# A Perceiver-style decoder on eight cores: keys loaded in four signalled groups, their parts saved as each is made, and another order of the first loads

## The chip, the cores and the metric

One Trainium2 chip; the same program runs on 8 cores, each with its own data. The time is the device time of the slowest core, in microseconds (us).

## The reference, cut to what matters

Two layers act on x (2 batches, 128 rows, 128 features); a context of 2048 rows a batch is attended twice.

```
x = x + xattn0(layernorm(x), context, mask0)        # one head of 128: softmax(q k^T / sqrt(128)) v, then Wo
x = x + read_write(layernorm(x))                    # causal products of rows with a decay
x = x + moe(layernorm(x))                           # 8 experts, the top 2 of a row
x = x + xattn1(layernorm(x), context, mask1, g)     # 16 heads of 8: softmax(q k^T / sqrt(8) + mask) * g, times v, then wo
x = x + self_attention(layernorm(x))                # causal, one head
x = x + soft_mixture(layernorm(x))                  # 16 experts of 64 slots
```

The change touches what comes before the 16 heads of `xattn1`: the first cross attention, and the keys of the second, k = context @ wk + bk, of 2048 rows.

## The kernel before

**Split.** A batch is shared by 4 cores. Each computes everything for all 128 rows up to the last layer, of whose output it makes 32 columns. The engines run programs of their own (SP: loads and stores; TensorE; VectorE; ScalarE; GpSimd), each in the order in which it is written, and wait for one another by named semaphores.

**Loads.** SP issues them all, on one queue. First `start` (the identity and x, 128 KB) and `first` (weights of the first attention, 403 KB), then the turned context `ctx_t` and `mask0` in two halves each, 512 KB a piece (L249 to L254); then `ctx_r` (1024 KB), `se` (512 KB), `second` (868 KB), `third` (708 KB), `mask1` and `g_t` (1024 KB each).

**First attention.** The key projection is folded into the query: TensorE multiplies the weights (L890), the normalised rows (L898) and then makes scores against `ctx_t`, four quarters of 512 columns (L906). VectorE widens the integer mask to 0 or 1e9 (L576) and adds it to a quarter of scores while it takes the minimum (L584, a custom instruction). The last minimum gives the arguments of the exponentials (L594), which ScalarE makes for four quarters (L373). TensorE turns the weights (`transpose_first`, L925), they are copied to `p0_t` (L378, L614), and TensorE sums them with `ctx_r` (`weigh_context`, L932). The sum is copied (L632), multiplied with the folded value weights (L949) and gives x1 (L636). GpSimd takes the root in each normalisation (L310). Then come x2 (the causal product, L652) and x3 (the experts, L687), and from x3 the queries of the 16 heads, which ScalarE copies (L427).

**Keys of the second attention.** TensorE projects them in four quarters (`project_keys`, L911) into the banks of the scores that have been masked. Each float32 key is split into three bfloat16 parts whose sum it is, in halves of 1024 columns: ScalarE makes part 0 (`first_part`, L382), VectorE takes it from the key (`without_first`, L602), ScalarE makes part 1 (`second_part`, L386), and VectorE subtracts again, by 512 columns (`third_part`, L609). VectorE's third parts stand at four places between other work: (0, 0) ahead of the copy L632, (0, 1) behind it, (1, 0) in the normalisation of x1, (1, 1) behind the copy of its turned rows. The heads need the parts in other partitions, so the way leads over DRAM: SP waits for a half's third parts, saves its three parts (L267, 256 KB each), waits for all six saves, and loads them back as `keys`: for a group of heads and each of two tiles of partitions, three loads of parts 0 and 1 (L273) and one of part 2 (L275), in rows of 2 KB. There are two groups: heads 0 to 3 and heads 4 to 15. Behind these loads stand those of the last layer's weights (`wu`, `wd`, `bd`, `wg`).

**The heads' loop.** For head i TensorE makes the scores of head i + 2 (`scores`, L1027, 4 matmuls), turns the weights of head i (L1046) and sums values of the head pair before (L1065). VectorE masks the scores (L720), ScalarE makes the exponentials (L432). The scores wait for keys only at the first head of a group:

```
if i == 0:
    pe.wait_ge(s["keys_in0"], 16 * 2 * (PARTS + 1))
    pe.wait_ge(s["v_copied"], 4)
if i == FIRST_HEADS:
    pe.wait_ge(s["keys_in1"], 16 * 2 * (PARTS + 1))
```

`keep_busy` (L883) issues matmuls of ones whose result nobody reads, at places named in the table `BUSY`.

## Time and profile before

| | us |
|---|---|
| median of 3 runs | 164.08 (162.9 to 164.49) |
| the profiled execution, its own time | 163.63 |
| span of the slowest core (7) from first to last instruction | 161.4 |
| spans of the 8 cores | 156.6 to 161.4 |
| TensorE, VectorE, ScalarE, GpSimd busy on core 7 | 138.4, 110.9, 89.3, 54.8 |
| loaded from DRAM and stored, one core | 20.3 MB |

The time of a run is that of the slowest core, with the launch; the span is what the trace covers. PE is TensorE's matmul, PEld its weight load, DVE VectorE, ACT ScalarE, POOL GpSimd, SP the engine that issues the loads. SPq is the sequencer of SP while it issues. A float32 matmul stands as two records. The granted clock (PEclk) is a share of 2.4 GHz; its two levels are 2.4 and 1.2 GHz.

### The profile page before, as it was taken

Reading aid. Unit: us, or ns where it says so; the run is one execution under the profiler, and the core shown is the slowest. Engines: PE = TensorE matmul, PEld = TensorE weight load, DVE = VectorE, ACT = ScalarE, POOL = GpSimd, SP = SyncE. Lnnn points to the kernel's source line nnn. Section 1 sums busy time; section 2 is a strip of 40 time slices with the busy share of each in tenths; the row PEclk is TensorE's granted clock in tenths of the full one; section 3 lists DMA queues with packets and bytes.
Section 4 is the critical chain, followed back from the end, with each engine's and each line's share of the span. In section 5 each row is a group of like instructions: output and inputs, shape, how many; then the busy total and the mean of one; then the engine's idle time right before and its main releaser. Section 6 shows DMA issues by size and latency. Waiting matters only on the chain.

```text
span 161.4 us, 2872 instructions; the slowest of 8 cores (156.6 to 161.4 us)
## 1 busy us (share of the span) xinstructions
PE 138.4 (86%) x1088; PEld 94.2 (58%) x1088; DVE 110.9 (69%) x248; ACT 89.3 (55%) x147; POOL 54.8 (34%) x63
## 2 busy tenths in 40 slices
PE   7689797559689985199999999999998868999994
PEld 7543397448557853046666656666766757455553
DVE  1345568765665889057999999999664445798862
ACT  3440687817414769245887989898910312564340
POOL 5500000210119465333467676766694110000000
PEclk9969889995975599858999999999999997799997
DMA  7899998665899999799200000000796000000000
GB/s 134 170 374 294 324 339 311 220 196 132 181 147 160 137 173 131 224 408 335 93 0 4 0 0 0 6 2 0 154 236 138 0 0 0 0 0 4 0 2 4
DMA packets 5501, 20.31 MB, mean 126 GB/s; under 512 B 752, under 2 KB 1008, under 8 KB 4720
## 3 DMA queue, kind: packets, MB, share of 16 engines
q1 hardware_dynamic: 5488, 20.13, 50.1%
q8 instruction: 8, 0.13, 0.3%
q14 instruction: 5, 0.04, 0.1%
HBM read 18.54 MB, written 1.59 MB: 125 GB/s over the span
## 4 chain that ended last, share of the span: by engine, by line
PE 50%; DMA 22%; SPq 8%; DVE 7%; issue 6%; ACT 3%; POOL 1%; POOLq 0%; DVEq 0%
PE ps L1046 18%; DMA keys_space<-k_dram 13%; PE ps L1065 10%; DMA early<-in_mask 7%; SPq L273 5%; PE ps L1027 4%; PE ps L1161 4%; DMA k_dram<-saved 2%; PE ps L1143 2%; PE ps L1170 2%; PE ps L1138 2%; PE ps L1181 2%; SPq L275 1%; DVE lg L584 1%; PE ps L1212 1%
## 5 line engine op out<-in xcount | busy, mean ns | idle before, releaser
L346 POOL TENSOR_TENSOR weighted<-pc,g_t 128x512 f32<-128x512 f32 x30 | 37.8, 1280 | 27.6 <-ACT pc L441 27.6
L720 DVE CUSTOM_DVE_ANT_0 lg<-ps,mask 128x2048 f32<-128x2048 f32 x16 | 36.7, 2291 | 10.2 <-PE ps L1027 9.8
L1046 PE MATMUL ps<-start,lg 128*128 128x128 f32 x256 | 37.3, 294 | 0.9 <-ACT lg L432 0.9
L1046 PEld LDWEIGHTS ps<-start,lg 128*128 128x128 f32 x256 | 29.8, 149 | 13.6 <-issue 8.9
L432 ACT ACTIVATE lg<-lg,cols 128x2048 f32<-128x2048 f32 x16 | 32.1, 2007 | 8.5 <-DVE cols L720 8.5
L730 DVE TENSOR_TENSOR weighted<-ps,g_t 128x512 f32<-128x512 f32 x34 | 21.9, 684 | 3.5 <-PE ps L1046 3.5
L441 ACT ACTIVATE pc<-ps 128x512 f32<-128x512 f32 x30 | 16.3, 583 | 6.0 <-PE ps L1046 5.9
L310 POOL TENSOR_TENSOR rstd<-ve,minus_half 128x1 f32<-128x1 f32 x6 | 3.7, 613 | 43.5 <-DVE ve L535 43.5
L1065 PE MATMUL ps<-weighted,v 128*32 128x256 f32 x256 | 17.6, 400 | 0.0
L1027 PE MATMUL ps<-keys_space,queries 56*128 56x512 bf16 x64 | 11.1, 431 | 5.1 <-DMA keys_space<-k_dram 4.6
L883 PE MATMUL ps<-ones 128*128 128x128 f32 x80 | 14.0, 326 | 1.0 <-POOL ones L312 1.0
L883 PEld LDWEIGHTS ps<-ones 128*128 128x128 f32 x80 | 12.7, 239 | 1.8 <-POOL ones L312 1.0
L1065 PEld LDWEIGHTS ps<-weighted,v 128*32 128x32 f32 x256 | 7.1, 112 | 5.9 <-issue 2.6
L373 ACT ACTIVATE lg<-lg,cols 128x512 f32<-128x512 f32 x4 | 3.2, 803 | 7.6 <-DVE cols L594 7.6
L427 ACT ACTIVATE queries<-ps 128x512 bf16<-128x512 f32 (+2 forms) x5 | 2.6, 510 | 7.8 <-PE ps L1008 7.8
L1027 PEld LDWEIGHTS ps<-keys_space,queries 56*128 56x128 bf16 x64 | 1.9, 97 | 8.1 <-DMA keys_space<-k_dram 4.8
L502 ACT ACTIVATE weighted<-ps 128x256 f32<-128x256 f32 x8 | 3.1, 382 | 5.6 <-PE ps L1170 5.6
L878 PE MATMUL ps<-start,xn 128*128 128x128 f32 x6 | 2.0, 328 | 4.6 <-DVE xn L539 4.6
L906 PE MATMUL ps<-context,t 128*128 128x512 f32 x8 | 5.3, 822 | 0.5 <-DMA context<-in_ctx_t 0.5
L1008 PE MATMUL ps<-q_split,spread 32*128 32x128 bf16 x48 | 4.8, 303 | 0.5 <-DVE q_split L695 0.3
L1161 PE MATMUL ps<-context,lg 128*64 128x256 f32 x32 | 5.1, 395 | 0.0
L1008 PEld LDWEIGHTS ps<-q_split,spread 32*128 32x128 bf16 x48 | 4.0, 137 | 1.8 <-issue 1.1
(236 smaller groups left out, 211.3 us busy)
## 6 DMA issues: line engine op xcount, KB each, us to landing
keys_space<-k_dram SPq DMA_DIRECT2D x6, 384.0 KB
early<-in_wu SPq DMA_DIRECT2D x1, 2048.0 KB, 25.3
context<-in_wg SPq DMA_DIRECT2D x1, 2048.0 KB, 31.8
keys_space<-in_bgu SPq DMA_DIRECT2D x2, 1024.0 KB, 10.9
k_dram<-saved SPq DMA_DIRECT2D x6, 256.0 KB, 3.3
context<-in_ctx_t SPq DMA_DIRECT2D x2, 512.0 KB, 8.4
early<-in_mask SPq DMA_DIRECT2D x2, 512.0 KB, 9.8
context<-in_ctx_r SPq DMA_DIRECT2D x1, 1024.0 KB, 12.7
```

The costliest lines, as they stand in the source:

```text
L273: sp.dma_start(keys[row + DH + r:row + ROWS:PARTS, heads, :], by_head[tile, heads, 0:2].rearrange("h p d t -> (p d) h t")).then_inc(s[f"ke ...
L346: pool.tensor_tensor(weights[i // 2 % 2][:, 4 * q:4 * q + 4, i % 2, :], pc[:, n % COPIES, :].rearrange("p (c n) -> p c n", c=4), g_t[:, 4 ...
L432: act.activation(ring[i % 3], ring[i % 3], ACT.Exp, bias=mn[:, i % 3:i % 3 + 1], scale=-1.0, accum_out=den1[:, i:i + 1]).then_inc(s["exp_r ...
L441: act.activation(pc[:, n % COPIES, :], ps[:, BANK[i, q], :], ACT.Copy).then_inc(s["pt_copied"], 1)
L720: dve.tensor_tensor_reduce(ring[i % 3], ps[:, 0:4, :].rearrange("p a n -> p (a n)"), mask1[:, :], 1.0, FAR, ALU.add, ALU.min, mn[:, i % 3: ...
L730: dve.tensor_tensor(weights[i // 2 % 2][:, 4 * q:4 * q + 4, i % 2, :], ps[:, BANK[i, q], :].rearrange("p (c n) -> p c n", c=4), g_t[:, 4 * ...
L883: mm(ps[:, bank, 0:128], ones[:, :], ones[:, :], start=True, stop=True)
L1008: ins = mm(ps[:, QUERY_BANKS[n], j * N:(j + 1) * N], spread[rows, r, j, :], q_split[rows, r, :], start=(r == 0), stop=(r == PARTS - 1))
L1027: ins = mm(ps[:, 2 * tile + half, :], queries[rows, i, :], keys[rows, i, half * 512:(half + 1) * 512], start=True, stop=True)
L1046: ins = tp(ps[:, bank, n * 128:(n + 1) * 128], ring[i % 3][:, c * 128:(c + 1) * 128], ident)
L1065: ins = mm(ps[32 * j:32 * j + 32, VALUE_BANKS[g], 0:256], v[:, c, 32 * (i // 4):32 * (i // 4) + 32], weights[g % 2][:, c, :, :].rearrange( ...
L1161: ins = mm(ps[64 * j:64 * j + 64, bank + p % 2, 0:F1], slots_t[:, 2 * p + j, :], weight[:, 2 * p + j, :], start=True, stop=True)
```

## The change

- **Loads.** `start` now also holds the query fold's weights and three small columns (258 KB); then come `ctx_t` and `mask0` whole (1024 KB each), then `first` with the rest (273 KB), `ctx_r`, `second` ahead of `se`, and the others as before.
- **Mask.** VectorE widens the first quarter, ScalarE the other three (a Relu of 1e9 - 1e9 x mask), once the whole mask is in. The masked scores are as before.
- **Order of the first attention.** ScalarE makes part 0 of the first half between the second and the third exponential; the last copy of `p0_t` and that of the value fold go to VectorE, the product `wob` to GpSimd. TensorE makes the value fold behind two quarters of keys. Six idle-time matmuls of `keep_busy` are added ahead of the scores, and one is taken from the first row.
- **Keys' parts.** `without_first` works by quarters. The third parts stand one place later each. SP saves part 0 of both halves, then part 1, each when it is made; then part 2 of the first half, upon which it loads tile 0 of the first group, and the same for the second half and tile 1.
- **Groups.** `keys` comes in four groups of four heads with a semaphore each, 32 loads in place of 16. The bytes are the same.

```diff
-FIRST_HEADS = 4
+KEY_GROUPS = ((0, 1, 2, 3), (4, 5, 6, 7), (8, 9, 10, 11), (12, 13, 14, 15))
...
-BUSY = {"loads": 9, "gates": 2, "queries' rows": 5, "query parts": 3, "first exponentials": 2,
+BUSY = {"loads": 8, "context": 6, "gates": 2, "queries' rows": 5, "query parts": 3, "first exponentials": 2,
...
-START = (("ident", 128), ("x", D))
-FIRST = (("wq_t", 128), ("wk_t", 128), ("bk", 1), ("wv_t", 128), ("wo", 128), ("bo_rows", 128),
-         ("bq", 1), ("bv", 1), ("decay", 1), ("log_alpha", 1), ("wk1_b", 1), ("wk1", 128), ("select", 4 * DH))
+START = (("ident", 128), ("x", D), ("wq_t", 128), ("wk_t", 128), ("bk", 1), ("bq", 1), ("decay", 1), ("log_alpha", 1))
+FIRST = (("wk1", 128), ("wv_t", 128), ("wo", 128), ("bo_rows", 128), ("bv", 1), ("wk1_b", 1), ("select", 4 * DH))
...
+            sp.dma_start(ctx_t, a["ctx_t"]).then_inc(s["ctxt_in"], 16)
+            sp.dma_start(mask0.bitcast(I32), a["mask0"]).then_inc(s["mask0_in"], 16)
             sp.dma_start(first[:, :], a["first"]).then_inc(s["first_in"], 16)
-            for half in range(2):
-                at = slice(half * HALF, (half + 1) * HALF)
-                sp.dma_start(ctx_t[:, at], a["ctx_t"][:, at]).then_inc(s[f"ctxt_in{half}"], 16)
-                sp.dma_start(mask0[:, at].bitcast(I32), a["mask0"][:, at]).then_inc(s[f"mask0_in{half}"], 16)
             sp.dma_start(ctx_r, a["ctx_r"]).then_inc(s["ctxr_in"], 16)
+            sp.dma_start(second[:, :], a["second"]).then_inc(s["second_in"], 16)
             sp.dma_start(se[:, :, :], a["slots"]).then_inc(s["slots_in"], 16)
-            sp.dma_start(second[:, :], a["second"]).then_inc(s["second_in"], 16)
             sp.dma_start(third[:, :], a["third"]).then_inc(s["third_in"], 16)
             sp.dma_start(mask1[:, :].bitcast(I32), a["mask1"]).then_inc(s["mask1_in"], 16)
             sp.dma_start(g_t[:, :, :], a["g_t"]).then_inc(s["g_in"], 16)
...
+            def save_keys(p, half):
+
+                at = slice(half * HALF, (half + 1) * HALF)
+                sp.dma_start(by_head[half, :, p], k_parts[:, p, at]).then_inc(s[f"k_saved{half}"], 16)
+
+            def load_keys(n, tile):
+
+                row, heads = TILE * tile, slice(KEY_GROUPS[n][0], KEY_GROUPS[n][-1] + 1)
+                for r in range(PARTS):
+                    sp.dma_start(keys[row + DH + r:row + ROWS:PARTS, heads, :],
+                                 by_head[tile, heads, 0:2].rearrange("h p d t -> (p d) h t")).then_inc(s[f"keys_in{n}"], 16)
+                sp.dma_start(keys[row:row + DH, heads, :],
+                             by_head[tile, heads, 2].rearrange("h d t -> d h t")).then_inc(s[f"keys_in{n}"], 16)
+
             for half in range(2):
-                sp.wait_ge(s["k_parts"], 2 * half + 2)
-                at = slice(half * HALF, (half + 1) * HALF)
-                for p in range(PARTS):
-                    sp.dma_start(by_head[half, :, p], k_parts[:, p, at]).then_inc(s["k_saved"], 16)
-            sp.wait_ge(s["k_saved"], 16 * 2 * PARTS)
-            for n, heads in enumerate((slice(0, FIRST_HEADS), slice(FIRST_HEADS, HEADS))):
+                sp.wait_ge(s["kp_first"], half + 1)
+                save_keys(0, half)
+            for half in range(2):
+                sp.wait_ge(s["kp_second"], half + 1)
+                save_keys(1, half)
+            sp.wait_ge(s["k_parts"], 2)
+            save_keys(2, 0)
+            sp.wait_ge(s["k_saved0"], 16 * PARTS)
+            load_keys(0, 0)
+            sp.wait_ge(s["k_parts"], 4)
+            save_keys(2, 1)
+            sp.wait_ge(s["k_saved1"], 16 * PARTS)
+            load_keys(0, 1)
+            for n in range(1, len(KEY_GROUPS)):
                 for tile in range(2):
...
+                    load_keys(n, tile)
...
-            act.wait_ge(s["fold_psum"], 3)
-            act.activation(folds[:, 129:385], ps[:, 7, 129:385], ACT.Copy).then_inc(s["fold_ready"], 1)
...
-            act.wait_ge(s["s0_args"], 1)
-            for q in range(4):
-                row = lg[:, 0, q * 512:(q + 1) * 512]
...
-            def copy_p0(q):
-                act.wait_ge(s["pt0_psum"], q + 1)
-                act.activation(p0_t[:, q * 512:(q + 1) * 512], ps[:, P0_BANKS[q], :], ACT.Copy).then_inc(s["pt0_late"], 1)
+            act.wait_ge(s["wide_bias_set"], 1)
+            act.wait_ge(s["mask0_in"], 16)
+            for q in range(1, 4):
+                row = mask0[:, q * 512:(q + 1) * 512]
+                act.activation(row, row.bitcast(I32), ACT.Relu, scale=-MASKED, bias=wide_bias).then_inc(s["mask0_wide"], 1)
...
             def second_part(half):
-                act.wait_ge(s["kp_left"], half + 1)
+                act.wait_ge(s["kp_left"], 2 * half + 2)
                 act.activation(part(1, half), k_full[:, half, :], ACT.Copy).then_inc(s["kp_second"], 1)
...
-            first_part(0)
-            copy_p0(2)
+            act.wait_ge(s["s0_args"], 1)
+            for q in range(4):
+                if q == 2:
+                    first_part(0)
+                row = lg[:, 0, q * 512:(q + 1) * 512]
+                act.activation(row, row, ACT.Exp, bias=bias0, scale=nflag, accum_out=den0_parts[:, q:q + 1])\
+                   .then_inc(s["s0_exp"], 1)
+            act.wait_ge(s["pt0_psum"], 3)
+            act.activation(p0_t[:, 1024:1536], ps[:, P0_BANKS[2], :], ACT.Copy).then_inc(s["pt0_act"], 1)
             first_part(1)
-            copy_p0(3)
+            second_part(0)
...
-            second_part(0)
             second_part(1)
...
-            wide_until = [widen_mask(0, 2)] * 4
+            dve.wait_ge(s["mask0_in"], 16)
+            link(dve.tensor_scalar(mask0[:, 0:512], mask0[:, 0:512].bitcast(I32), 0, MASKED, ALU.is_equal, ALU.mult))
             for q in range(4):
                 at = slice(q * 512, (q + 1) * 512)
-                dve.wait_ge(s["dve_chain"], wide_until[q])
+                if q:
+                    dve.wait_ge(s["mask0_wide"], q)
...
-                if q < 2:
-                    wide_until[q + 2] = widen_mask(q + 2, 1)
...
+            dve.wait_ge(s["fold_psum"], 3)
+            dve.tensor_copy(folds[:, 129:385], ps[:, 7, 129:385]).then_inc(s["fold_ready"], 1)
...
-            def without_first(half):
-
+            def without_first(q):
+
+                half, at = q // 2, slice(q % 2 * 512, (q % 2 + 1) * 512)
                 dve.wait_ge(s["kp_first"], half + 1)
-                dve.scalar_tensor_tensor(out=k_full[:, half, :], in0=wide(half), scalar=w["wk1_b"], in1=part(0, half),
+                dve.scalar_tensor_tensor(out=k_full[:, half, at], in0=ps[:, q, :], scalar=w["wk1_b"], in1=part(0, half)[:, at],
                                          op0=ALU.add, op1=ALU.subtract).then_inc(s["kp_left"], 1)
...
+            copy_p0(0)
+            copy_p0(1)
+            without_first(0)
+            without_first(1)
+            dve.wait_ge(s["fold_ready"], 3)
+            link(dve.tensor_tensor(xb[:, :], x[0], w["bo_rows"], ALU.add))
+            step(dve.tensor_tensor(xb[:, :], xb[:, :], folds[:, 257:385], ALU.add))
+            copy_p0(3)
             dve.wait_ge(s["s0_exp"], 4)
             link(dve.tensor_reduce(den0, den0_parts, AX_X, ALU.add))
             step(dve.reciprocal(rinv0, den0))
-            dve.wait_ge(s["fold_ready"], 3)
-            link(dve.tensor_tensor(xb[:, :], x[0], w["bo_rows"], ALU.add))
-            without_first(0)
-            without_first(1)
-            step(dve.tensor_tensor(xb[:, :], xb[:, :], folds[:, 257:385], ALU.add))
-            third_part(0, 0)
+            without_first(2)
...
-            third_part(0, 1)
+            without_first(3)
...
-            normalise(x[1], 1, lambda: third_part(1, 0))
+            normalise(x[1], 1, lambda: third_part(0, 0))
...
-            third_part(1, 1)
+            third_part(0, 1)
...
-            embedding_statistics(0, 1)
+            third_part(1, 0)
...
-            normalise(x[2], 2, lambda: embedding_statistics(2, 3, 4))
+            normalise(x[2], 2, lambda: third_part(1, 1))
+            embedding_statistics(0, 1)
...
+            embedding_statistics(2)
...
+            embedding_statistics(3, 4)
...
-            pe.wait_ge(s["first_in"], 16)
+            pe.wait_ge(s["start_in"], 16)
...
-            pe.wait_ge(s["fold_src"], 2)
-            mm(ps[:, 7, 129:257], w["wv_t"], w["wo"], start=True, stop=True)
-            mm(ps[:, 7, 257:385], ones[:, :], wob[:, :], start=True, stop=True).then_inc(s["fold_psum"], 1)
...
+            keep_busy("context", 3)
             pe.wait_ge(s["qp_ready"], 1)
+            pe.wait_ge(s["ctxt_in"], 16)
             for q in range(4):
-                if q % 2 == 0:
-                    pe.wait_ge(s[f"ctxt_in{q // 2}"], 16)
                 mm(ps[:, q, :], t0[:, :], ctx_t[:, q * 512:(q + 1) * 512], start=True, stop=True).then_inc(s["s0_psum"], 1)
...
-            for q in range(3):
-                project_keys(q)
+            pe.wait_ge(s["first_in"], 16)
+            project_keys(0)
+            project_keys(1)
+            pe.wait_ge(s["fold_src"], 1)
+            mm(ps[:, 7, 129:257], w["wv_t"], w["wo"], start=True, stop=True)
+            mm(ps[:, 7, 257:385], ones[:, :], wob[:, :], start=True, stop=True).then_inc(s["fold_psum"], 1)
+            project_keys(2)
...
+            transpose_first(1)
             project_keys(3)
-            transpose_first(1)
...
-                if q % 2 == 0:
-                    pe.wait_ge(s["kp_left"], q // 2 + 1)
+                pe.wait_ge(s["kp_left"], q + 1)
...
-                    pe.wait_ge(s["keys_in0"], 16 * 2 * (PARTS + 1))
                     pe.wait_ge(s["v_copied"], 4)
-                if i == FIRST_HEADS:
-                    pe.wait_ge(s["keys_in1"], 16 * 2 * (PARTS + 1))
+                for n, heads in enumerate(KEY_GROUPS):
+                    if i == heads[0]:
+                        pe.wait_ge(s[f"keys_in{n}"], 16 * 2 * (PARTS + 1))
```

On SP, the loads from `g_t` on, as they stand before. A row with x3 is three loads with another r; 16x4x1024 is 16 rows of partitions, 4 heads and 1024 bfloat16.

```order
L260 DMA g_t<-in_g_t 128x2048
L267 DMA k_dram<-saved 16x8x1024 [waits k_parts]
L267 DMA k_dram<-saved 16x8x1024 x2
L267 DMA k_dram<-saved 16x8x1024 [waits k_parts]
L267 DMA k_dram<-saved 16x8x1024 x2
L273 DMA keys_space<-k_dram 16x4x1024 [waits k_saved]
L273 DMA keys_space<-k_dram 16x4x1024 x2
L275 DMA keys_space<-k_dram 8x4x1024
L273 DMA keys_space<-k_dram 16x4x1024 x3
L275 DMA keys_space<-k_dram 8x4x1024
L273 DMA keys_space<-k_dram 16x12x1024 x3
L275 DMA keys_space<-k_dram 8x12x1024
```

And now, until the first tile of the second group:

```order
L258 DMA g_t<-in_g_t 128x2048
L264 DMA k_dram<-saved 16x8x1024 [waits kp_first] x2
L264 DMA k_dram<-saved 16x8x1024 [waits kp_second] x2
L264 DMA k_dram<-saved 16x8x1024 [waits k_parts]
L270 DMA keys_space<-k_dram 16x4x1024 [waits k_saved0]
L270 DMA keys_space<-k_dram 16x4x1024 x2
L272 DMA keys_space<-k_dram 8x4x1024
L264 DMA k_dram<-saved 16x8x1024 [waits k_parts]
L270 DMA keys_space<-k_dram 16x4x1024 [waits k_saved1]
L270 DMA keys_space<-k_dram 16x4x1024 x2
L272 DMA keys_space<-k_dram 8x4x1024
L270 DMA keys_space<-k_dram 16x4x1024 x3
```

The first save no longer waits for the third parts, but a save and two waits now stand between the two tiles of the first group; the eight large loads of 12 heads each have become six times four loads, of which the first three are shown.

On ScalarE, from the last start-up function to the exponential of the decay, before:

```order
L364 ACTIVATE cols<-first 128x1
L367 ACTIVATE folds<-ps 128x256
L373 ACTIVATE lg,cols<-lg,cols 128x512 x4
L382 ACTIVATE saved<-ps,first 128x1024
L378 ACTIVATE weighted<-ps 128x512
L382 ACTIVATE saved<-ps,first 128x1024
L378 ACTIVATE weighted<-ps 128x512
L399 ACTIVATE second<-second,cols 128x128
L386 ACTIVATE saved<-early 128x1024 x2
```

and now (`saved` holds the keys' parts, `weighted` p0_t, `early` the mask and the key's rest):

```order
L381 ACTIVATE cols<-start 128x1
L387 ACTIVATE early<-early,cols 128x512 x3
L409 ACTIVATE lg,cols<-lg,cols 128x512 x2
L393 ACTIVATE saved<-ps,first 128x1024
L409 ACTIVATE lg,cols<-lg,cols 128x512 x2
L412 ACTIVATE weighted<-ps 128x512
L393 ACTIVATE saved<-ps,first 128x1024
L397 ACTIVATE saved<-early 128x1024
L417 ACTIVATE second<-second,cols 128x128
L397 ACTIVATE saved<-early 128x1024
```

Three widenings are added ahead of the exponentials, a keys' part has moved between them, and one copy behind them is gone.

On TensorE, from the last product of the query fold to the first products with `ctx_r`, before:

```order
L901 MATMUL ps<-t,ones 128x1
L906 MATMUL ps<-context,t 128x512 x4
L911 MATMUL ps<-context,first 128x512 x3
L925 MATMUL ps<-start,lg 128x128 x4
L911 MATMUL ps<-context,first 128x512
L925 MATMUL ps<-start,lg 128x128 x4
L932 MATMUL ps<-weighted,context 128x128 x4
```

and now:

```order
L916 MATMUL ps<-t,ones 128x1
L900 MATMUL ps<-ones 128x128 x6
L921 MATMUL ps<-context,t 128x512 x4
L926 MATMUL ps<-context,first 128x512 x2
L932 MATMUL ps<-first 128x128
L933 MATMUL ps<-wob,ones 128x128
L926 MATMUL ps<-context,first 128x512
L945 MATMUL ps<-start,lg 128x128 x8
L926 MATMUL ps<-context,first 128x512
L955 MATMUL ps<-weighted,context 128x128 x4
```

The value fold (L932, L933), which stood ahead of the scores, is now between the keys' quarters (L926), and two quarters are turned (L945) ahead of the last quarter of keys.

## Rows read from the trace of the kernel before

**Rows 1.** The cores: span and mean granted clock of cores 2, 6 and 7.
```profile
core 2: 159.2 us, clock 0.928
...
core 6: 156.6 us, clock 0.918
core 7: 161.4 us, clock 0.905
```

**Rows 2.** The chain that ended last, core 7: start, us, what.
```profile
3.03 12.25 DMA early<-in_mask
...
17.45 0.75 DVE lg L584
...
18.81 3.31 ACT lg L373 x8
22.12 1.00 ACT saved L382
23.12 0.57 ACT weighted L378
...
26.49 0.57 issue
...
27.95 0.34 DVE x L636
...
32.94 3.37 DMA k_dram<-saved
36.32 0.62 SPq L273
...
47.43 21.52 DMA keys_space<-k_dram
```

**Rows 3.** TensorE's timeline, scores on core 7: start, us, form, idle time before.
```profile
49.09 0.83 PE L1027 MATMUL ps<-keys_space,queries 56*128 56x512 bf16 x4
...
60.03 0.61 PE L1027 MATMUL ps<-keys_space,queries 56*128 56x512 bf16 x4
68.99 1.03 PE L1027 MATMUL ps<-keys_space,queries 56*128 56x512 bf16 x4 [5.30 <-DMA keys_space<-k_dram]
74.49 0.60 PE L1027 MATMUL ps<-keys_space,queries 56*128 56x512 bf16 x4
...
81.88 0.39 PE L1027 MATMUL ps<-keys_space,queries 56*128 56x512 bf16 x2
```

**Rows 4.** The same: core 2, heads 3 and 5; then core 6, heads 4 and 5.
```profile
59.83 0.61 PE L1027 MATMUL ps<-keys_space,queries 56*128 56x512 bf16 x4 [0.47 <-DVE cols L720]
...
71.99 0.61 PE L1027 MATMUL ps<-keys_space,queries 56*128 56x512 bf16 x4
...
67.73 0.61 PE L1027 MATMUL ps<-keys_space,queries 56*128 56x512 bf16 x4 [2.72 <-DMA keys_space<-k_dram]
71.31 0.61 PE L1027 MATMUL ps<-keys_space,queries 56*128 56x512 bf16 x4
```

**Rows 5.** Stretches of core 7: us, busy us of each engine, clock, DMA, GB/s.
```profile
69.00:75.00 6.00, 6.00 (x40) 3.00 (x40) 3.57 (x4) 3.10 (x4) 1.27 (x1) 0.65 1.03 416
75.00:118.00 43.00, 43.00 (x438) 28.03 (x437) 39.94 (x53) 36.34 (x52) 28.65 (x23) 1.00 0.18 45
```

**Rows 6.** DMA issues of core 7: KB each, median us from issue to landing.
```profile
mask<-in_mask SPq DMA_DIRECT2D x1, 1024.0 KB, 20.9
g_t<-in_g_t SPq DMA_DIRECT2D x1, 1024.0 KB, 22.4
```

**Rows 7.** Timeline of core 7: scores, mask, saves of the keys' parts, mask1.
```profile
9.11 6.72 PE L906 MATMUL ps<-context,t 128*128 128x512 f32 x8
...
10.04 0.69 DVE L576 TENSOR_SCALAR early<-early 128x1024 f32<-128x1024 int32 x1 [0.35 <-DMA early<-in_mask]
...
27.97 5.55 SPq L267 DMA_DIRECT2D k_dram<-saved  x6
...
30.43 2.00 ACT L409 ACTIVATE mask<-mask 128x1024 f32<-128x1024 int32 x2
```

52 lines of the change are left out of this document (23 added, 29 removed).

## The prediction

> **What bounds the kernel now.** I read first the spans of the cores: 156.6 to 161.4 us; the page is of core 7, the slowest [rows 1]. Then the chain that ended last. Up to 69 us it is hardly TensorE at all: the mask's last load until 15.3, VectorE and ScalarE to x1 at 27.95, the saves of the keys' parts until 36.3, SP issuing key loads one by one, and then a single load of 21.52 us, from 47.43 to 68.95 [rows 2]. Only behind it is the chain TensorE. The third view is TensorE's timeline of the scores (L1027), four matmuls for each head. On core 7 head 3 starts at 60.03, head 4 at 68.99 after 5.30 us idle, released by the key load, head 5 at 74.49, head 7 at 81.88 [rows 3]. The settled pace is so 7.4 us for two heads. From head 3 to head 5 it took 14.5: 7.1 more, of which 5.3 are the wait. The other 1.8 come behind it: from 69 to 75 us the granted clock is 0.65, much of it the 1.2 GHz level, after TensorE had stood still; from 75 to 118 it is 1.00 [rows 5]. Core 6 is the counterproof: idle 2.72 us, then 3.58 us to head 5, a full pace [rows 4]. From 75 to 118 us TensorE is busy 43.00 of 43 us and VectorE 39.94 [rows 5], so what the scores gain the end gains.
>
> **The four groups of keys.** Head 4 waits for all 12 later heads (2 x (3 x 384 + 192) = 2688 KB, issued from about 43.9, the loads of heads 0 to 3 being the first eight from 36.32). With four groups it waits for 896 KB. The 2688 KB took 68.95 - 43.9 = 25 us, so a third takes 8.4 at the same pace. Heads 0 to 3 are in by 49.09, where scores start without waiting for a DMA [rows 2, 3]: at most 12.8 us for 896 KB. Group 1 is thus in at 52.3 if nothing moves, at 62 if groups take 12.8 us from 49.1. It is wanted at 60.03 + 3.7 = 63.7 before, 62.3 with the gain below. Group 2 (61, at worst 75) is wanted at 77, group 3 (69, at worst 87) at 92. So I take the wait as gone whole; behind it nothing is late next but TensorE itself. The slow clock behind the wait goes too, since nothing stops TensorE there. On core 7 that is 7.1 us, on core 2 71.99 - 59.83 - 7.4 = 4.8 [rows 4]. Bounds: 0 (keys late as now) to 7.1. SP issues 32 key loads for 16, at 0.6 us each [rows 2], some 10 us more; behind them stand only wu, wd, bd and wg, for the last layer.
>
> **A rule against it.** The rows show loads overlapping: six saves of 256 KB are issued from 27.97 to 33.5 and all in DRAM by 36.3 [rows 2, 7], 8.3 us in all and 3.4 for the last. The Trainium skill (DMA: Bandwidth & Descriptors, Anatomy of one DMA, fitted there for another issuing path) gives every DMA about 2.0 us fixed and then bytes at 436 GB/s, an argument for few large ones. Taken one after the other, its figures would make six such saves 15.6 us; the trace has 8.3, so the fixed part overlaps here, and the sum takes no price for it.
>
> **Parts to DRAM as each is made.** Now SP waits for the third parts, sends the last half until 32.9, waits 3.37, and loads from 36.32 [rows 2]. Afterwards parts 0 and 1 leave early, at 20 to 27 us, but behind mask1 and g_t, which land 20.9 and 22.4 us after their issue at 7.6 and 8.6, at 28.5 and 31.0 [rows 6]; so they are in by about 33. The third parts come later than now: each is moved one place back on VectorE, the last into the normalisation of x2, at about 32.7. SP's row is then: the wait, four loads of tile 0 from 33 to 35.4, the last save to 36 with its wait (3.4 us; up to 8.3), four loads until 42 (up to 46.8). At the pace of the later groups (448 KB, 4.2 us) heads 0 to 3 are in at 46, at worst (12.8 us) at 59.6. The scores want them at 47.7. I take nothing gained and nothing lost, near the first value, since the 8.4 us for 896 KB are of the same kind of load.
>
> **Start.** The mask's last piece lands at 15.28 behind 2579 KB in all, its first half, with 1555 KB, at 10.04 [rows 2, 7]. Now 258 + 1024 + 1024 = 2306 KB are ahead or in it: 10.04 + 751/1024 x 5.24 = 13.9. VectorE then widens one quarter (0.44, of 0.69 for two of them together) and masks four (0.75 and a small gap each), where it now widens two and masks three: 13.9 + 0.44 + 3 x 0.78, and from the last masking to the exponentials 1.36 as from 17.45 to 18.81: 18.1, -0.7. Bounds: +0.6 if the mask comes at 15.28 still; -1.6 where the last score, which TensorE now ends at 15.83 [rows 7], becomes the limit. ScalarE's three widenings of 512 columns lie beside VectorE's: the nearest rows are 0.57 for a copy of 512 and 1.00 for 1024 of int32 (2.00 for two), so 0.55 each, 1.7 in all [rows 2, 7]. ScalarE has nothing else until the exponentials; uncovered they would cost the 1.7. The query fold starts earlier with the smaller load, hidden by the context, which by the same reckoning (1282 KB) is whole at about 9, when the scores start now.
>
> **Exponentials to x1.** Now the copy of the output (L632) begins 8.25 us behind the exponentials' start, held 0.57 by a third part on VectorE, and x1 9.14 behind [rows 2]. Afterwards one keys' part (1.00) stands between the exponentials, the second behind the copies, and the last copy goes to VectorE: 3.31 + 1.00 + 0.6 for transposes + 0.69 + 0.55 for the last four products + 0.2 of handing over = 6.4 to the output; x1 at 7.6, a gain of 1.5. TensorE pays for it: the keys' projection now waits for `first`, which lands with the 2579th KB, at 15.3, and the value fold (0.6) stands between its quarters. A quarter is as large as one of L906, whose four take 6.72 at half clock [rows 7], so 0.85 at full clock. Four quarters, the fold, four groups of transposes (0.6) and four of products (0.55) are 8.6 us from 15.3: 23.9, while the output above ends at 18.1 + 6.4 = 24.5. TensorE is thus as good as full, and any gap gives gain back. I take -1.0 (0 to -1.5). The product `wob` on GpSimd lies beside TensorE's keys; uncovered it would cost its own half microsecond at most.
>
> **To the queries.** One statistics instruction now stands on VectorE ahead of the router's weights, the others beside waits; small instructions take 0.2 to 0.34 (x1's own): +0.25. ScalarE still widens mask1 (2.00, from 30.43) ahead of the copy that x2 needs. As mask1 lands at 28.5 that is done at 30.5 at the earliest, and x1 at 26.3 wants the copy at 30.6: no price, but a limit for any x1 that comes earlier.
>
> **The sum.** Up to the first scores -0.7 - 1.0 + 0.25 = -1.4: 47.7. Core 7: 161.4 - 1.4 - 7.1 = 152.9. Core 2: 159.2 - 1.4 - 4.8 = 153.0, as slow. The profiled execution took 163.63, 2.2 more than its span, and the median of the three runs is 0.45 above it: 153.0 + 2.2 + 0.45 = 155.7.
>
> **Rivals.**
> - The clock takes its share elsewhere: a slow stretch like that of 69 to 75 us [rows 5], moved by the earlier start into the heads' loop or the last layer. For: cores with equal code differ, 156.6 to 161.4. Against: 1.00 from 75 to 118. Its price is core 7's restart against core 6's, 5.5 - 3.6 = 1.9, and some of the start's gain: 158.2.
> - The start gains nothing, since the mask lands no earlier or TensorE's longer row ahead of the transposes eats it, and only the wait goes: 155.7 + 1.4 = 157.1.
> - The groups don't do what they say: the DMA engines serve all that is issued side by side, and a group's last piece lands as long after its issue as the last load does now, 21.5 us. Group 1, issued by 46.8, would be in at 68.3, TensorE would wait 6.0 us with the 1.8 of slow clock behind: 163.5, no change. For: that last load is of 192 KB alone. Against: all of heads 0 to 3 took 12.8 us from the first issue at most. By the skill's figures (the same section) a group taken load by load is 6 x 2.3 + 2 x 2.15 = 18 us, and group 1 would be in at about 64; no run here shows that.
> - Slower: SP waits for the last save before it may load the second tile of heads 0 to 3, and that save's packets queue behind those of the first tile. If these keys land at L, the scores start then and the time is 155.7 + (L - 47.7). From L = 49.3 to 56.1 the gain shrinks, and from 57.8 the kernel is over 1% slower than before; at both upper bounds above, 46.8 + 12.8 = 59.6, it takes 167.6.
>
> **Chances.** Forecast 0.68; clock 0.16; start 0.07; groups late 0.05; slower 0.04. The first three are faster by over 1% (1.6 us, about what a measurement of this kernel can tell from no change), 0.91; groups late is within it, 0.05; slower 0.04. Downward the start's bounds leave 1.4, and the last stage 1.6 (from head 5 to the end core 6 takes 156.6 - 71.31 = 85.3, core 7 86.9 [rows 1, 3, 4]): 152.6. Upward the range takes in the clock, the start and 2 us of late first keys: 160.2.
>
> **What would show it.** Right: no idle time of TensorE for a DMA before any head's scores; head 3 to head 5 in 7.4 us on all cores with a clock near 1.00; exponentials at 18.1, x1 at 26.3; scores of head 0 near 47.7, released by the queries. Wrong: the first scores released by a DMA; a wait before head 4, 8 or 12; a slow stretch inside the heads' loop behind head 2; exponentials no earlier than 18.8.

## The result and the profile after

The kernel after takes 154.83 us (median of 4 runs, 154.61 to 154.95), the kernel before 163.49 on the same chip (162.84 to 164.49): a ratio of 0.9465, 95% interval 0.939 to 0.954. Run again beside the last experiments the same kernel gave 154.77 us and a ratio of 0.9456 (0.942 to 0.949). The forecast was 155.7. In some executions, whatever the kernel, the cores of one die show a lower granted clock and take longer; the times and ratios of the experiments leave these out, so one_signal has a single time and saves_late none.

The cores answer to [rows 1]. They are closer together, 150.3 to 153.0, and core 7 is still the slowest.

```profile
core 2: 150.6 us, clock 0.943
...
core 6: 151.8 us, clock 0.933
core 7: 153.0 us, clock 0.933
```

The chain that ended last, core 7, answers to [rows 2] (start, us, what):

```profile
8.38 2.77 PE ps L900 x12
11.14 4.75 PE ps L921 x8
...
18.91 0.94 PE ps L945 x8
...
26.41 1.80 PE ps L981 x16
28.23 0.60 ACT v L401
28.83 1.89 ACT mask L426 x2
30.72 0.18 ACT t L428
...
32.93 0.94 POOL rstd L325
...
35.75 1.91 PE ps L1001 x2
...
48.16 0.97 PE ps L1049 x4
```

The load of the mask is gone from it, and so are the saves, SP and the 21.5 us of one key load. From 8 to 26 us it is TensorE: fillers (L900), the scores of the context (L921), the keys' projection, transposes, products. Then ScalarE widens mask1 (L426), and x2 waits for the copy behind it.

TensorE's timeline of the scores, core 7, answers to [rows 3]: no row has idle time for a DMA, and from head 3 (60.23) to head 5 (67.50) it takes 7.27 us where it took 14.46.

```profile
48.10 1.04 PE L1049 MATMUL ps<-keys_space,queries 56*128 56x512 bf16 x4
...
60.23 0.61 PE L1049 MATMUL ps<-keys_space,queries 56*128 56x512 bf16 x4 [0.36 <-DVE cols L737]
63.92 0.61 PE L1049 MATMUL ps<-keys_space,queries 56*128 56x512 bf16 x4
67.50 0.61 PE L1049 MATMUL ps<-keys_space,queries 56*128 56x512 bf16 x4
```

Stretches of core 7 (the columns of [rows 5]). The clock at 69 to 75 us is 1.00, no longer 0.65, but from 48 to 60 it is 0.58, where the row of before has 0.69 from 49 to 60. The stretch of 134 to 139 us had 0.66 before; the same work, now at 126 to 131, has 1.00.

```profile
48.00:60.00 12.00, 11.87 (x82) 8.44 (x80) 8.48 (x14) 7.33 (x10) 8.04 (x5) 0.58 0.84 168
69.00:75.00 6.00, 6.00 (x68) 4.00 (x58) 5.83 (x9) 5.14 (x10) 4.39 (x4) 1.00 0.88 296
126.00:131.00 5.00, 4.11 (x23) 2.90 (x24) 3.58 (x8) 1.75 (x9) 0.00 (x0) 1.00 0.00 0
```

The same two kinds of row for the kernel before:

```profile
134.00:139.00 5.00, 4.79 (x19) 3.89 (x20) 2.67 (x7) 1.51 (x8) 0.00 (x0) 0.66 0.00 0
49.00:60.00 11.00, 10.65 (x83) 7.79 (x80) 8.83 (x17) 7.32 (x11) 7.24 (x4) 0.69 1.10 147
```

On core 7 the 8.4 us are: 1.0 to the scores of head 0 (49.09 to 48.10), 1.2 lost from head 0 to head 3 (10.94 to 12.13), 7.2 gained from head 3 to head 5, and 1.4 from there to the end (86.9 to 85.5). One core is a thin sample, so here are the starts of the same instructions as means over the eight cores, read from each core's timeline (us from the span's start):

| kernel | exponentials | x1 | x2 | x3 | head 0 | head 3 | head 5 | span |
|---|---|---|---|---|---|---|---|---|
| before | 17.98 | 27.30 | 32.65 | 42.06 | 48.00 | 59.64 | 72.87 | 159.3 |
| after | 16.15 | 24.93 | 30.29 | 40.69 | 46.46 | 58.56 | 65.83 | 151.2 |
| after, run again | 17.34 | 26.27 | 31.67 | 41.78 | 47.62 | 59.60 | 66.81 | 152.3 |
| only_groups | 18.13 | 27.25 | 32.53 | 42.30 | 48.16 | 59.81 | 67.03 | 153.4 |
| two_groups | 16.53 | 25.32 | 30.65 | 40.36 | 46.20 | 58.03 | 75.80 | 162.6 |
| no_busy_context | 16.79 | 25.57 | 30.86 | 40.69 | 46.70 | 58.50 | 65.77 | 152.0 |
| widen_on_vector | 18.61 | 27.39 | 32.70 | 42.82 | 48.74 | 60.47 | 67.72 | 153.8 |
| more_fill | 16.70 | 25.49 | 30.79 | 39.85 | 45.58 | 56.75 | 63.95 | 149.9 |

The third line says how far one execution can be read: in another of the same kernel the exponentials start 1.2 us later. The start has gained 0.4 to 1.5 us by head 0. The step from head 3 to head 5, 13.2 before and 7.2 or 7.3 after, is worth 6 and repeats within 0.1. From head 0 to head 3 the kernel after loses 0.3 to 0.5 in the mean (11.6 before, 12.1 and 12.0 after); core 7, with 1.2, is not typical. Behind head 5 it gains 0.9 to 1.1 (86.4 before, 85.3 and 85.5 after).

That last number has to be read with care. Among the kernels below with loads of four or six heads, which all do the same work behind head 5, it is 85.6 to 87.1. In the longer ones, some cores have a lower clock near the end, as core 2 of one_signal from 131 to 149 us, where every core of the kernel after has 1.00:

```profile
131.00:149.00 18.00, 17.83 (x142) 9.46 (x146) 14.47 (x37) 8.53 (x20) 0.00 (x0) 0.81 0.01 1
```

### The profile page after: what moved, and what is told of

Its sections match the earlier page's. It is cut to its first block, busy times and chain, and to the rows that moved or that the text cites. A ratio compares the mean times of both kernels' runs of the same rounds, so it can differ in the third digit from the quotient of the medians.

```text
span 153.0 us, 2912 instructions; the slowest of 8 cores (150.3 to 153.0 us)
## 1 busy us (share of the span) xinstructions
PE 138.0 (90%) x1098; PEld 95.7 (63%) x1098; DVE 110.5 (72%) x249; ACT 90.0 (59%) x148; POOL 55.8 (36%) x65
## 4 chain that ended last, share of the span: by engine, by line
PE 75%; DVE 8%; issue 8%; ACT 3%; DMA 2%; POOL 2%; POOLq 0%; DVEq 0%
PE ps L1068 20%; PE ps L1087 10%; PE ps L1049 6%; PE ps L1183 4%; PE ps L900 3%; PE ps L921 3%; PE ps L1030 3%; PE ps L955 2%; PE ps L981 2%; PE ps L926 2%; DMA start<-in_start 2%; PE ps L1192 2%; POOL rstd L325 2%; PE ps L1203 2%; PE ps L1160 1%
## 5 line engine op out<-in xcount | busy, mean ns | idle before, releaser
L363 POOL TENSOR_TENSOR weighted<-pc,g_t 128x512 f32<-128x512 f32 x30 | 37.8, 1283 | 20.1 <-ACT pc L458 20.1
L1068 PEld LDWEIGHTS ps<-start,lg 128*128 128x128 f32 x256 | 28.7, 145 | 13.1 <-issue 7.5
L1068 PE MATMUL ps<-start,lg 128*128 128x128 f32 x256 | 35.9, 287 | 0.9 <-ACT lg L449 0.9
L900 PE MATMUL ps<-ones 128*128 128x128 f32 x90 | 16.5, 339 | 1.0 <-POOL ones L328 1.0
L1087 PE MATMUL ps<-weighted,v 128*32 128x256 f32 x256 | 16.7, 384 | 0.0
L900 PEld LDWEIGHTS ps<-ones 128*128 128x128 f32 x90 | 15.0, 249 | 1.8 <-POOL ones L328 1.0
L981 PEld LDWEIGHTS ps<-second,context 128*128 128x128 f32 x32 | 5.6, 263 | 1.0 <-issue 1.0
L981 PE MATMUL ps<-second,context 128*128 128x128 f32 x32 | 5.8, 348 | 0.0
L497 ACT ACTIVATE lg<-ps,cols 128x128 f32<-128x128 f32 x4 | 1.4, 366 | 6.3 <-DVE cols L812 6.3
L921 PE MATMUL ps<-context,t 128*128 128x512 f32 x8 | 5.0, 779 | 0.0
```

Of the source, the lines that this page charges most:

```text
L363: pool.tensor_tensor(weights[i // 2 % 2][:, 4 * q:4 * q + 4, i % 2, :], pc[:, n % COPIES, :].rearrange("p (c n) -> p c n", c=4), g_t[:, 4 ...
L900: mm(ps[:, bank, 0:128], ones[:, :], ones[:, :], start=True, stop=True)
L921: mm(ps[:, q, :], t0[:, :], ctx_t[:, q * 512:(q + 1) * 512], start=True, stop=True).then_inc(s["s0_psum"], 1)
L981: ins = mm(ps[:, q, n * 128:(n + 1) * 128], ctx_t[:, t:t + 128], w["wv1"], start=True, stop=True)
L1068: ins = tp(ps[:, bank, n * 128:(n + 1) * 128], ring[i % 3][:, c * 128:(c + 1) * 128], ident)
L1087: ins = mm(ps[32 * j:32 * j + 32, VALUE_BANKS[g], 0:256], v[:, c, 32 * (i // 4):32 * (i // 4) + 32], weights[g % 2][:, c, :, :].rearrange( ...
```

## Experiments

Ratios are to the kernel before on the same chip. one_signal and saves_late have no ratio and are read by their rows. The edits are cut to what matters; `...` stands for what is left out.

**Which part carries the gain: only_groups, two_groups, weights_held.** The first is the kernel before with four key groups and nothing else:

```diff
-            for n, heads in enumerate((slice(0, FIRST_HEADS), slice(FIRST_HEADS, HEADS))):
+            for n, heads in enumerate(slice(g[0], g[-1] + 1) for g in KEY_GROUPS):
...
-                    pe.wait_ge(s["keys_in0"], 16 * 2 * (PARTS + 1))
...
-                if i == FIRST_HEADS:
-                    pe.wait_ge(s["keys_in1"], 16 * 2 * (PARTS + 1))
+                if i % 4 == 0:
+                    pe.wait_ge(s[f"keys_in{i // 4}"], 16 * 2 * (PARTS + 1))
```

The second is the kernel after with two:

```diff
-KEY_GROUPS = ((0, 1, 2, 3), (4, 5, 6, 7), (8, 9, 10, 11), (12, 13, 14, 15))
+KEY_GROUPS = ((0, 1, 2, 3), (4, 5, 6, 7, 8, 9, 10, 11, 12, 13, 14, 15))
```

> The kernel before with one edit: the keys of heads 4 to 15 are loaded and signalled in three groups of four heads instead of one of twelve. Theory (the groups carry the gain, as the prediction has it): no idle time of TensorE for a DMA ahead of any head's scores, head 3 to head 5 in 7.2 to 7.6 us on every core, scores(0) still at about 49.1 on core 7, and about 156.8 us where the kernel before takes 163.5, so -6 to -7.5. Rival 1 (the wait is only part of it, the early start and the early parts are needed too): TensorE still waits for group 1, and the time is 159 or more. Rival 2 (the slow stretch of the clock moves): the wait is gone, but a slow stretch stands in the heads' loop or the last layer, 158 to 159.

Measured: 157.4 us, ratio 0.9595 (0.952 to 0.967). TensorE waits for no key, and heads 3 to 5 take 7.2 us in the mean. The first theory holds: the split alone brings 6.6 of 8.7 us. The other 2.1 are not the start's alone. Head 0 comes 0.5 to 1.7 us later than in the kernel after, and 0.9 to 1.0 us stands behind head 5, where cores 4 and 5 of only_groups have a clock of 0.82 from 131 to 149 us.

> The kernel after with its key groups put back to two (heads 0 to 3, heads 4 to 15); all else as after. Theory W (the last keys landed late before because the weights of the last layer, issued right behind them, shared the DMA engines with them): now eight loads are issued where there were 24, the weights are issued early again, the keys of heads 4 to 15 land at about 68 as before, head 4 waits some 5 to 6 us, and the time is about 161 to 162. Theory S (the early saves and loads make the keys earlier by themselves): they land at 61 to 62, the wait is under 1 us, and the time is 155 to 156.

Measured: 165.7 us, ratio 1.011 (1.004 to 1.018). The rest of the change without the split is slower than before, where the expectation had said 161 to 162. The scores of head 0 come 1.8 us earlier in the mean, but the last keys 2.4 us later (core 7: 71.42 for 68.99), and the wait is 8.76 instead of 5.30:

```profile
58.91 0.61 PE L1049 MATMUL ps<-keys_space,queries 56*128 56x512 bf16 x4 [0.18 <-DVE cols L737]
71.42 1.04 PE L1049 MATMUL ps<-keys_space,queries 56*128 56x512 bf16 x4 [8.76 <-DMA keys_space<-k_dram]
77.84 0.60 PE L1049 MATMUL ps<-keys_space,queries 56*128 56x512 bf16 x4
```

SP's queue of the same run shows most of the delay: it waits from 36.5 to 40.6 for the last save before it may load the second tile of heads 0 to 3. The first load of heads 4 to 15 is so issued at 43.1:

```profile
35.97 0.55 SPq L264 DMA_DIRECT2D k_dram<-saved  x1
40.62 1.82 SPq L270 DMA_DIRECT2D keys_space<-k_dram  x3
42.48 0.59 SPq L272 DMA_DIRECT2D keys_space<-k_dram  x1
43.11 1.82 SPq L270 DMA_DIRECT2D keys_space<-k_dram  x3
```

In the kernel before it is issued at 41.40. The 43.91, which the prediction took for the first, is the second tile of heads 4 to 15:

```profile
40.76 0.59 SPq L275 DMA_DIRECT2D keys_space<-k_dram  x1
41.40 1.82 SPq L273 DMA_DIRECT2D keys_space<-k_dram  x3
43.26 0.60 SPq L275 DMA_DIRECT2D keys_space<-k_dram  x1
43.91 3.48 SPq L273 DMA_DIRECT2D keys_space<-k_dram  x3
```

So 1.7 of the 2.4 us on core 7 are the later issue (1.5 of 2.4 in the mean of the cores); the loads themselves take 28.3 us instead of 27.6. The early saves and the order of SP's row put the late keys back here.

Theory S falls. That the keys came sooner in the kernel after is due to the split. To find how, the weights that stood right behind them before were held back:

```diff
+            sp.wait_ge(s["keys_in1"], 16 * 2 * (PARTS + 1))
             sp.dma_start(wu, a["wu"]).then_inc(s["wu_in"], 16)
```

> The kernel before with one wait added: SP issues the last layer's wu, wd, bd and wg only when all keys are in; still two groups of keys. Theory W: without the 2 MB of wu beside them the keys of heads 4 to 15 land at 61 to 63 instead of 68.95 on core 7, so head 4's wait is 0 to 1.5 us, and the time falls to 156.5 to 158, nearly what the four groups give. The weights come some 12 us later and are still long in time (wanted at about 115). Theory S (the size of the loads or their number decides): the keys land at 68 to 69, head 4 waits as before, 163.5.

Measured: 160.5 us (the mean of two), ratio 0.981 (0.970 to 0.992). The cores differ: on core 2 head 4 starts at 63.37 where it started at 66.8, on core 7 it still waits 4.51 (core 2, then core 7):

```profile
63.37 0.61 PE L1028 MATMUL ps<-keys_space,queries 56*128 56x512 bf16 x4 [0.69 <-DMA keys_space<-k_dram]
```

```profile
67.21 1.03 PE L1028 MATMUL ps<-keys_space,queries 56*128 56x512 bf16 x4 [4.51 <-DMA keys_space<-k_dram]
```

In the mean of the cores the wait falls from 4.2 to 2.2 us, and the last key is in at 64.5 instead of 67.5. The weights' share of the DMA engines is real: 3.1 us by the ratio (1.3 to 5.0), more than a third of the gain and not nearly all. Both theories miss: the keys come 3 us sooner without the weights beside them, and something else still makes them slow. In only_groups, where SP issues the weights at 55.6 in the mean and not at 46.8, the last key is in at 60.1.

**Signals or size: one_signal.** The kernel after keeps its 24 small loads, but head 4 waits for all of them.

```diff
-                for n, heads in enumerate(KEY_GROUPS):
-                    if i == heads[0]:
-                        pe.wait_ge(s[f"keys_in{n}"], 16 * 2 * (PARTS + 1))
+                for n in {0: (0,), 4: (1, 2, 3)}.get(i, ()):
+                    pe.wait_ge(s[f"keys_in{n}"], 16 * 2 * (PARTS + 1))
```

> The kernel after, its 24 loads of four heads each as they are, but TensorE waits before head 4 for all the keys of heads 4 to 15, as before the change. Theory P (the smaller pieces make the keys come sooner, the signals matter little): the keys are all in at 60.7 to 62.1 as after, head 4 is wanted at 61.4 to 64, so TensorE waits 0 to 0.7 us and the time is 154.6 to 155.8. Theory G (the separate signals carry the gain, as the prediction's sum had it): head 4 waits several us, 159 or more.

Measured: 156.6 us, a single time. In the profile no core is idle for a DMA ahead of head 4; the largest gap there is 0.40 us, on core 6:

```profile
59.07 0.61 PE L1048 MATMUL ps<-keys_space,queries 56*128 56x512 bf16 x4 [0.32 <-DVE cols L737]
63.23 0.61 PE L1048 MATMUL ps<-keys_space,queries 56*128 56x512 bf16 x4 [0.40 <-issue]
```

Theory P holds by the rows: the signals are worth 0.4 us at most. The time is 1.8 us over the kernel after, but not for the wait: head 5 starts at 66.22 in the mean, between the 65.83 and 66.81 of the kernel after, and the span behind it is 86.9 us instead of 85.3 and 85.5, with a clock of 0.81 from 131 to 149 us on cores 0 to 3. The keys simply come sooner when the same bytes are fetched in smaller pieces.

**Why smaller pieces are faster: two_groups_paced, six_heads.** The view that shows it is the DMA of 45 to 57 us, when nearly all bytes are the keys' own, in packets of 2 KB. Core 7, loads of twelve heads (kernel before):

```profile
DMA packets 932, 1.77 MB, mean 147 GB/s; under 512 B 70, under 2 KB 70, under 8 KB 932
...
q1 hardware_dynamic: 932, 1.77, 107.5%
```

Loads of four heads (kernel after):

```profile
DMA packets 1182, 1.95 MB, mean 163 GB/s; under 512 B 235, under 2 KB 235, under 8 KB 1181
...
q1 hardware_dynamic: 1181, 1.94, 83.0%
```

The last figure is the time of all packets as a share of 16 engines' time. 16 x 12 us x 1.075 over 932 - 70 packets of 2 KB are 239 ns for one before, and 168 after. With loads of twelve heads the engines were full and moved less. The edit of the first of the two experiments, by which SP issues a load only when the one before last has landed:

```diff
+                def signal(k):
+                    k += (PARTS + 1) * tile
+                    if n and k > 1:
+                        sp.wait_ge(s[f"late{k - 2}"], 16)
+                    return s[f"late{k}"] if n else s["keys_in0"]
```

> The kernel after with two groups (twelve heads in the second, in loads of 384 KB), where SP issues the k-th of the eight late loads only when the (k-2)th has landed, so that at most two are in flight. Unpaced, a packet of 2 KB took 233 ns in the mean on core 7 from 43 us on, against 161 with pieces of four heads. Theory Q (many loads in flight slow each packet down): the packets fall to about 160 ns, the keys of heads 4 to 15 land at 61 to 64, the time is 155 to 158. Theory F (the form of a load over twelve heads is slow): packets stay at 220 ns or more, keys land at 68 or later, and the time is 162 to 166.

Measured: 166.3 us, ratio 1.015 (1.008 to 1.022); head 4 waits 9.60 us on core 7 and starts at 71.81. A packet takes 198 ns and the engines are busy 70%: neither theory's packet, though the keys come as late as theory F said (68 or later). A short backlog makes packets somewhat quicker, but two loads of twelve heads in flight carry only 118 GB/s. What the pauses cost here is not separated from what the form of the load costs. The second takes loads of six heads:

```diff
-KEY_GROUPS = ((0, 1, 2, 3), (4, 5, 6, 7), (8, 9, 10, 11), (12, 13, 14, 15))
+KEY_GROUPS = ((0, 1, 2, 3), (4, 5, 6, 7, 8, 9), (10, 11, 12, 13, 14, 15))
```

> The kernel after with the keys of heads 4 to 15 in two groups of six heads instead of three of four: 16 loads of 192 and 96 KB for 24 of 128 and 64. A packet of 2 KB took 155 to 163 ns with loads of four heads and 235 with loads of twelve. Theory F (the more heads a load spans, the slower its packets): 180 to 210 ns, all in at 63 to 65; head 4 waits for its group 0 to 1.5 us (six heads now, in at 55 to 57, wanted at 62: none), head 10 is wanted at 84, so the time stays 154.5 to 155.5. Theory Q (a deep backlog slows the packets; at 0.6 us an issue six heads are issued in a third less time than now): packets 200 to 235 ns, all in at 64 to 67. Theory N (neither, the twelve-head load is a case of its own): 150 to 165 ns, all in at 60 to 62.

Measured: 155.2 us, ratio 0.950 (0.943 to 0.957).

```profile
DMA packets 1098, 2.12 MB, mean 177 GB/s; under 512 B 154, under 2 KB 154, under 8 KB 1085
...
q1 hardware_dynamic: 1097, 2.10, 106.9%
```

| core 7 | loads of the late keys | ns of a 2 KB packet, 45 to 57 us | GB/s, 45 to 57 us | late loads issued, us | last late key in, us |
|---|---|---|---|---|---|
| only_groups | 4 heads | 149 | 182 | 40.6 to 56.0 | 59.8 |
| one_signal | 4 heads | 162 | 173 | 41.0 to 56.7 | 61.2 |
| after | 4 heads | 168 | 163 | 41.5 to 57.5 | 61.4 |
| after, run again | 4 heads | 161 | 173 | 42.9 to 57.9 | 62.4 |
| six_heads | 6 heads | 218 | 177 | 40.6 to 50.5 | 63.3 |
| two_groups | 12 heads | 229 | 147 | 43.1 to 52.1 | 71.4 |
| before | 12 heads | 239 | 147 | 41.4 to 48.6 | 68.9 |
| weights_held | 12 heads | 256 | 138 | 41.8 to 48.7 | 67.2 |
| two_groups_paced | 12 heads, two in flight | 198 | 118 | 42.6 to 64.0 | 71.5 |

The packet's time is worked out for each kernel as above. By itself it misleads: with six heads packets are slow because they share full engines, and the rate is as high as with four. With twelve heads the rate itself is lower by a tenth to a quarter. With four heads it is mostly SP that sets the pace: in the kernel after it takes 16.0 us to issue 24 loads with 2688 KB, an estimate of 172 GB/s from these two numbers, and the last key is in 3.9 us behind the last issue, with the engines 83% busy. What they would carry in loads of four heads if these were issued faster, no run here shows. The packet of six_heads (218 ns) is over theory F's 180 to 210 and within Q's 200 to 235; the last key, at 63.3 on core 7 and 64.7 in the mean, fits F's 63 to 65 and, in the mean, Q's 64 to 67; no head waits. Which of the two it is stays open.

**The early saves: saves_late.** All six saves when the third parts are made, and all loads behind one wait, as before.

> The kernel after, with the six saves issued as before: each half's three when its third part is made, and all of heads 0 to 3 loaded when all are saved. Theory (the early saves are what keeps the keys off the path now that the third parts come later): the last save is issued at 33.5 to 34, in DRAM at 36.5 to 37, the keys of heads 0 to 3 are in at 44.5 to 45.5, the scores want them at 46 to 48: no wait, and the time is 154.5 to 155.5, the same as after. The early saves are then worth nothing, as the prediction had it. Rival: six saves at once and all loads behind them bring the keys at 47 to 49, TensorE waits up to 2 us before head 0, and the time is 156 to 157.

Measured by the rows alone: three of eight cores wait for the first keys, 0.20 to 0.39 us; core 4:

```profile
45.69 0.97 PE L1041 MATMUL ps<-keys_space,queries 56*128 56x512 bf16 x4 [0.35 <-DMA keys_space<-k_dram]
```

The early saves are worth 0.4 us at most, and only where the queries are early.

**The start: no_busy_context, widen_on_vector.** The first removes the six matmuls ahead of the context's scores (`"context": 0`), the second has VectorE widen all four quarters (a widening before each masking in place of the wait for ScalarE).

> The kernel after without the six matmuls of 128 columns ahead of the first context scores (BUSY['context'] 0). They end at 11.1 on core 7, 2.8 us behind the landing of the context and 1.8 us behind the query's. Theory K (they cost): the first scores start at 9.1 to 9.6 instead of 11.0; the mask is in at 11.8, so exponentials start 0.5 to 1.2 us earlier, x1 is at 25.2 to 25.8, and the widening of mask1 (mask1 in at 26.2, done 30.2) then holds x2: scores(0) 0.2 to 0.6 earlier, time -0.3 to -0.6. Rival C (they keep the clock): the granted clock of the scores and of the keys' projection is at its low level for longer, the exponentials come as late as now or later, and the time is 0 to +1.

Measured: 155.8 us, ratio 0.953 (0.945 to 0.960), about 1 us over both measurements of the kernel after, though the intervals overlap. Stretch 8 to 15 us on core 0, first after, then without the matmuls (the clock is third from the end of the row):

```profile
8.00:15.00 7.00, 6.26 (x20) 2.91 (x19) 3.07 (x8) 1.95 (x3) 1.73 (x7) 1.00 0.99 318
```

```profile
8.00:15.00 7.00, 5.18 (x6) 2.18 (x7) 1.66 (x5) 1.58 (x3) 0.99 (x4) 0.57 0.99 316
```

The rival holds for the clock. The four matmuls of the context's scores (eight records) show it on every core: 3.60 to 3.67 us on five cores of the kernel after and 4.46 to 5.00 on three (in its second execution four and four), but 5.24 to 6.68 on all eight without the fillers; core 0, after and then without:

```profile
9.28 3.67 PE L921 MATMUL ps<-context,t 128*128 128x512 f32 x8 [0.47 <-DMA context<-in_ctx_t]
```

```profile
9.82 6.64 PE L921 MATMUL ps<-context,t 128*128 128x512 f32 x8 [2.11 <-DMA context<-in_ctx_t]
```

The matmuls that seemed to stand in the way on core 7 buy the clock on most of the others. Core 7 of the kernel after is a case where they don't: they take 2.91 us instead of 1.58, the scores start at 10.94 and take 4.95, and its exponentials are the last of all (17.44).

That this clock is worth time is not shown. By the table the exponentials without the fillers (16.79) lie between the two executions of the kernel after (16.15 and 17.34), and so does head 0; head 5 (65.77) is no later than in either. The 0.7 to 0.9 us more stand behind head 5 (86.2 for 85.3 and 85.5), where cores 4 and 5 have a clock of 0.81 from 131 to 149 us and where these matmuls have long been done.

> The kernel after, but VectorE widens all four quarters of the first mask itself, each ahead of its masking (0.43 us each), and ScalarE none. Theory (VectorE from the mask's landing at 11.8 sets the exponentials): three widenings more, +1.3 us on the exponentials (15.3 to 17.4 now on the eight cores, 16.6 to 18.2 then), x1 as much later, and the limit by mask1's widening far off, so the time is +0.8 to +1.3: 155.7 to 156.3. Rival (the context's scores on TensorE set them, as on core 7, where masking waits 0.67 and 0.65 us for TensorE): +0 to +0.5 on core 7, under 155.4.

Measured: 156.8 us, ratio 0.957 (0.950 to 0.964), about 2 us over after. VectorE's row on core 7 runs from 13.60 to 19.38 without idle time, 5.8 us where core 0 of the kernel after needs 4.1. A widening takes up to 0.57 us there and not 0.43 as the expectation had it. ScalarE's three widenings are hidden, as the prediction said, and by these two rows they cost uncovered what it said (1.7). In the mean of the cores the exponentials follow VectorE's first widening by 5.8 us instead of 4.3 and 4.7, a cost of 1.1 to 1.5; the rest of their delay is that the mask was in 0.2 to 1.0 us later in this execution.

**The slow clock ahead of the heads: more_fill, after_again, fill_context3.** TensorE gets more empty matmuls where it is idle: five ahead of x2's rows, three more ahead of x3's, one ahead of the query parts.

```diff
-BUSY = {"loads": 8, "context": 6, "gates": 2, "queries' rows": 5, "query parts": 3, "first exponentials": 2,
+BUSY = {"loads": 8, "context": 6, "mixture": 5, "gates": 2, "queries' rows": 8, "query parts": 4, "first exponentials": 2,
...
             project_values(2)
+            keep_busy("mixture", 5)
```

> The kernel after with more matmuls that compute nothing in TensorE's idle time ahead of the self attention: five ahead of the transpose of x2's rows (idle 1.68 us on core 0, 0.26 each at full clock), three more ahead of x3's (idle 1.07), one more ahead of the query parts. Theory (the slow stretches of the clock at 29 to 41 and 46 to 56 us follow from these idle gaps): one of the two is shorter or gone on most cores, head 0 to head 3 takes 11.1 to 11.5 us instead of 12.1, and the time is -0.5 to -1.5 against after_again. Rival (the slow stretches don't depend on these gaps): they stand, the fillers delay the transposes by up to 0.5 each where the clock is low, and the time is 0 to +1.

> The kernel after, unchanged, on the same chip as more_fill and six_heads, to compare them with. Theory: 154.4 to 155.4, with keys of heads 4 to 15 in by 60.5 to 62.5 and a clock of 0.93 to 0.95. Rival: the difference between the early runs of no_busy_context (155.8) and after (154.8) was of the chip and not of the kernel; then this gives 155.5 or more.

Measured: 154.2 us, ratio 0.9426 (0.939 to 0.946), against 154.77 and 0.9456 (0.942 to 0.949) of after_again. Core 2 from 29 to 60 us, after, then more_fill:

```profile
29.00:60.00 31.00, 25.79 (x158) 18.80 (x158) 21.49 (x65) 14.78 (x22) 10.28 (x7) 0.72 0.69 156
```

```profile
29.00:60.00 31.00, 24.70 (x187) 19.45 (x187) 24.00 (x67) 16.48 (x26) 10.91 (x8) 0.89 0.72 165
```

With 29 instructions more TensorE is busy for a microsecond less, since its clock is 0.89 instead of 0.72. In the mean of the cores x2 to x3 takes 9.1 us instead of 10.1 to 10.4, and head 0 to head 3 takes 11.2 instead of 12.0 to 12.1. The mean span falls by 1.3 to 2.4 us and the time by 0.5 only, since it is that of the slowest core, and core 0 was one with a late start (exponentials at 17.56) and a slow stretch behind. The intervals overlap; the clock's part is shown by the rows, the gain in time is likely and not settled.

> The kernel more_fill with three instead of six matmuls ahead of the context's scores. With six, cores whose clock is low there start these scores at 10.6 to 11.2 instead of 8.3 to 9.7; without any, the clock fell at 7.3 to 9.0 us on six of eight cores and the exponentials came up to 2 us later. Theory (three are enough to keep the clock and cost half of the delay): scores start at 10.0 at the latest, exponentials at 15.5 to 17.0 on all cores, time 153.3 to 154.0, ratio to before about 0.940. Rival (three are too few): a slow stretch of 6.8 us stands at 7 to 16 us on several cores, exponentials at 17 to 18 there, time 154.5 or more.

Measured: 153.9 us, ratio 0.940 (0.935 to 0.945), on another chip than more_fill. The time, the ratio and the scores' starts (8.8 to 9.95) are the theory's. The rows are in part the rival's: exponentials come at 16.0 to 17.5, two of eight cores have a slow stretch of 6.8 us and four one of 3.4 from 7 us on, and four cores a slower clock behind 129 us. The interval overlaps with that of more_fill, so three matmuls and six can't be told apart in time.

## Why the prediction held, and where it did not

- **The wait before head 4.** Taken as gone whole with the slow clock behind it, 7.1 us on core 7: it is 7.2. The step that failed is how: "a third takes 8.4 at the same pace", with group 1 in at 52.3 and group 3 at 69. The old pace was misread to begin with: the late loads are issued from 41.4 and not from 43.9, so they took 27.5 us and a third of them 9.2. In the kernel after the last key packet of group 1 is in at 50.5 on core 7 and that of group 3 at 61.4, because the pace itself rose. By one_signal it would not have mattered whether the groups had signals of their own.
- **The first rule weighed.** The rule of the Trainium skill (DMA: Bandwidth & Descriptors, Anatomy of one DMA) was taken as an argument for few large loads, and priced at nothing. Here few large loads were the fault: 384 KB apiece moved at 147 GB/s, 128 KB at 163 to 182. The same page of the Trainium skill advises in its section on Bandwidth, for loads over 128 partitions issued from GpSimd, batches of 1 MiB or more for 75% of the peak. No load of the keys is as large; between 128 and 384 KB, in rows of 2 KB gathered over heads and issued from SP, the measurement goes the other way, and it decides.
- **SP's issues.** 32 issues of 0.6 us put wu's issue 10.9 us later on core 2 (46.00 to 56.85). It was priced at nothing since the weights are wanted late; by weights_held the delay is itself a gain, up to 3.1 us. And it is this issuing that sets when the last group lands.
- **Parts to DRAM.** "Nothing gained, nothing lost": 0 to 0.4. The wait for the last save is there, 2.9 us on core 7 and 4.1 in two_groups. With four groups it is hidden; in two_groups it puts the late keys back.
- **The mask.** Forecast to land at 13.9, it is used from 11.91. The term reckoned the DMA engines to serve bytes in strict order from the rows of before; the sum -0.7 for the exponentials is 1.4 on core 7 and 1.8 in the mean (0.6 in the run again).
- **To x1.** The eight cores take 8.8 us from exponentials to x1 where they took 9.3: a gain of 0.5, not 1.0. The chain shows TensorE full there, as the prediction said it might be.
- **To the scores.** Instead of +0.25 it is +0.8 from x1 to head 0 in the mean (20.7 to 21.5), nearly all between x2 and x3 (9.4 before, 10.4 and 10.1 after). 0.4 of it is the inverse root on GpSimd, which takes longer beside the third part that the change moved there (see the last section). The rest goes with the clock, which is low from about 30 to 40 us. Neither step was in the sum. more_fill gives as much back, by the clock: 20.1. So head 0 came at 48.10 for 47.7 on core 7.
- **The limit by mask1's widening** is there in the chain, as forecast.
- **The sum.** 153.0 on core 7 was forecast as 152.9, and that it is so near is luck: it came from terms that cancel, a start 0.4 short, 1.2 lost between head 0 and head 3, and 1.4 gained where a slow stretch near the end did not return. The 0.9 us by which the time itself is under 155.7 come almost whole from the step from span to time: 2.2 + 0.45 were added, and it is 1.9 for the profiled execution, with the median 0.1 below that. The rival of the moved clock happened, in front of the wait and not behind it, and its reverse happened at the end.

## What to carry to other kernels

When one transfer is late, look at what its packets take and at the rate of that stretch before its size is divided by the number of pieces: splitting a strided load can change its speed, and one run that keeps the pieces but waits for all tells this from the effect of the signals. Look also at what is queued right behind the late transfer, and at how fast its pieces are issued. A part of a change that makes the work ahead of a late transfer faster buys nothing alone (1.1% slower here, as it also put the transfer back), and at most a quarter of the gain once the transfer is out of the way. Empty matmuls in TensorE's real waits are to be judged by the clock, the span of every core and the time, since here the first two moved clearly and the time hardly.

## Not expected of the hardware

- Loads of 16 partitions by twelve heads in rows of 2 KB ran at 138 to 147 GB/s with the DMA engines full, the same bytes in loads of four heads at 163 to 182 with the engines 82 to 85% busy, at about the pace at which SP issued them. Two large ones in flight moved 118. The cause was not found.
- On core 0 of no_busy_context, 2.11 us of idle TensorE stand ahead of the context's four matmuls of 512 columns, which take 6.64 us instead of 3.67. The Trainium skill (TensorE: Matmul & The Clock Gate, HAM oscillation) tells of such a loss behind waits for DMA, and the granted clock of 1.00 and 0.57 agrees. That this one wait is the cause is not shown: on core 5 the same matmuls take 6.09 with no wait right ahead of them.
- The inverse root on GpSimd takes 0.93 to 0.95 us where a third part runs beside it on VectorE, and 0.55 where none does. The kernel before has one of each, at x1 and at x2 (core 7):

```profile
29.10 0.93 POOL L310 TENSOR_TENSOR rstd<-ve,minus_half 128x1 f32<-128x1 f32 x1 [20.87 <-DVE ve L535]
34.34 0.55 POOL L310 TENSOR_TENSOR rstd<-ve,minus_half 128x1 f32<-128x1 f32 x1 [4.31 <-DVE ve L535]
```

The kernel after has a third part beside both:

```profile
27.39 0.95 POOL L325 TENSOR_TENSOR rstd<-ve,minus_half 128x1 f32<-128x1 f32 x1 [11.79 <-DVE ve L552]
32.93 0.93 POOL L325 TENSOR_TENSOR rstd<-ve,minus_half 128x1 f32<-128x1 f32 x1 [4.59 <-DVE ve L552]
```

From x2 to its normalised rows it is 1.74 or 1.75 us on all eight cores of before, only_groups and weights_held, and 2.12 to 2.14 on all of every other kernel here. No run moves the third part alone.
